# Window ranges packed into one word, slot fetches interleaved with scatters, and most of x loaded during the count matrix

### What does this kernel compute?

```python
# x: 3125 x 256; src, dst: 50000 edges, sorted by dst
x = x + gnn(layernorm(x), src, dst)     # three graph convolutions and a linear layer
x = x + ffn(layernorm(x))               # mixture of 8 experts, top 1, capacity 489

def conv(h, W, b):                      # norm = deg^-1/2 at both ends; a loop at each node
    m = (h @ W)[col] * norm[:, None]
    return segment_sum(m, row, n) + b   # followed by relu
# widths 256 -> 512 -> 512 -> 512, then 512 -> 256
def expert(e, buf):                     # buf: the tokens of expert e, 489 x 256
    return relu(buf @ w1[e] + b1[e]) @ w2[e] + b2[e]
# y of a token = its expert's row * its gate probability
```

### What does the change do?

`ranges` holds one word for each window, the first edge tile in the low 10 bits and the count above them. Both engines load 8 registers per block rather than 16 and take each word apart with register operations, VectorE with an AND and a shift, TensorE with a shift. The first 8 tiles of x are loaded on SyncE's queue during block 2 of the count matrix, into an area of their own; the remaining 17 are issued by SyncE after the degrees have come back, where ScalarE issued all of them when the last window was done. TensorE's filler products after the degrees go from 9 to 8 (two instructions each). In the last convolution the first two tiles of the residual x are issued before the head's weights. GpSimd fetches the rows of experts 0 and 1 at the start, and those of expert e+2 piece by piece, each behind the scatter of the same piece of expert e.

```diff
-        ranges = sb("ranges", [P, NW + WPT, 2], I32)
+        ranges = sb("ranges", [P, NW + WPT], I32)
...
+            dve.scalar_tensor_tensor(out=ranges[:, 0:NW], in0=n_i, scalar=float(1 << FIRST_BITS), in1=n_f,
+                                     op0=ALU.mult, op1=ALU.add).then_inc(ranges_set, 1)
...
-                dve.load(range_regs, ranges[0:1, bass.ds(d * WPT, WPT), :].rearrange("p w r -> p (w r)"))
+                dve.load(range_regs, ranges[0:1, bass.ds(d * WPT, WPT)])
...
-            def block(d, q, n_reg, first_reg):
+            def block(d, q, range_reg):
+                dve.reg_alu(first_reg, range_reg, (1 << FIRST_BITS) - 1, ALU.bitwise_and)
+                dve.reg_alu(n_reg, range_reg, FIRST_BITS, ALU.logical_shift_right)
...
-                pe.load(range_regs, ranges[0:1, bass.ds(d * WPT, WPT), :].rearrange("p w r -> p (w r)"))
-                n_of = [pe.snap(range_regs[2 * q], min_val=1, max_val=XT // MORE + 1) for q in range(WPT)]
+                pe.load(range_regs, ranges[0:1, bass.ds(d * WPT, WPT)])
                 for q in range(WPT):
-                    window(d, q, n_of[q])
+                    pe.reg_alu(range_regs[q], range_regs[q], FIRST_BITS, ALU.logical_shift_right)
+                    window(d, q, pe.snap(range_regs[q], min_val=1, max_val=XT // MORE + 1))
...
+                if d == 2:                       # SyncE, in the loop over blocks
+                    sp.wait_ge(t["pads_out"], 16)
+                    for i, (a, b) in enumerate(zip(CUTS, CUTS[1:NPIECE])):
+                        sp.dma_start(t["x_first"][:, a:b, :], io["x"][a * P:b * P, 0:P]
+                                     .rearrange("(t p) f -> p t f", p=P)).then_inc(h_landed[i], 16)
...
+            sp.wait_ge(win_ready, RING + NW)
+            sp.wait_ge(edges_in, 144)            # the degrees are back
+            a = CUTS[NPIECE - 1]
+            sp.dma_start(h_in[:, a:NT - 1, :], io["x"][a * P:(NT - 1) * P, 0:P]
+                         .rearrange("(t p) f -> p t f", p=P)).then_inc(h_landed[NPIECE - 1], 16)
+            sp.wait_ge(pads_set, 6)
+            sp.dma_start(h_in[0:LAST, NT - 1, :], io["x"][(NT - 1) * P:N, 0:P]).then_inc(h_landed[NPIECE - 1], 16)
...
-            act.wait_ge(win_ready, RING + NW)
-            for i, (a, b) in enumerate(zip(CUTS, CUTS[1:])):
-                full = min(b, NT - 1)
-                act.dma_start(h_in[:, a:full, :], io["x"][a * P:full * P, 0:P]
-                              .rearrange("(t p) f -> p t f", p=P)).then_inc(h_landed[i], 16)
-            act.wait_ge(pads_set, 6)
-            act.dma_start(h_in[0:LAST, NT - 1, :], io["x"][(NT - 1) * P:N, 0:P]).then_inc(h_landed[NPIECE - 1], 16)
...
+                    if layer == 2 and g == 0:    # ahead of wfc, bfc, gate_w, gate_b
+                        sp.dma_start(x2[:, 0:LT, :], io["x"][0:LT * P, :]
+                                     .rearrange("(t p) d -> p t d", p=P)).then_inc(group_landed[1], 16)
-                    if layer == 2 and 1 <= g <= NG:
+                    if layer == 2 and 2 <= g <= NG:
...
-            fetch(0)
+            for e in range(2):
+                for s in range(ST):
+                    fetch(e, s)
             pool.wait_ge(t["x_shown"], 16 * (NG + (LT > 1 and NT % LT == 0)))
             for e in range(NE):
-                if e + 1 < NE:
-                    fetch(e + 1)
                 for s in range(ST):
                     ...
                     ).then_inc(out_rows_out, 16)
+                    if e + 2 < NE:
+                        fetch(e + 2, s)
```

More of the change, by code:

```diff
@@ L55 @@
 MORE_BITS = 2
+FIRST_BITS = 10
 XT = ET_USED + 8
@@ L83 @@
 FMAX = float(np.finfo(np.float32).max)
-BUSY_BEFORE_ROOTS = (14, 9)
+BUSY_BEFORE_ROOTS = (14, 8)
 BUSY_BEFORE_PEAK = 9
@@ L123, in build @@
         t["pad_rows"] = t["work"][:, 13312:13312 + H]
+        t["x_first"] = t["work"][:, 14336 - CUTS[2] * P:14336].rearrange("p (t f) -> p t f", t=CUTS[2])
         for name, shape, dt in (
@@ L334, in _ @@
             pool.tensor_copy(ident16[:, :], ident[:, :]).then_inc(consts_set, 1)
-            pool.memset(ranges[:, NW:NW + WPT, :], 1).then_inc(consts_set, 1)
+            pool.memset(ranges[:, NW:NW + WPT], 1 + (1 << FIRST_BITS)).then_inc(consts_set, 1)
             pool.memset(ones_row, 1.0).then_inc(consts_set, 1)
@@ L403, in _ @@
             then(dve.tensor_scalar(n_i, n_f, float(GT), float(2 * MORE - GT - 1), ALU.max, ALU.add))
-            dve.tensor_scalar(ranges[:, 0:NW, 0], n_i, MORE_BITS, None,
-                              ALU.logical_shift_right).then_inc(ranges_set, 1)
+            then(dve.tensor_scalar(n_i, n_i, MORE_BITS, None, ALU.logical_shift_right))
             dve.wait_ge(consts_set, 10)
-            dve.scalar_tensor_tensor(out=ranges[:, 0:NW, 1], in0=lo_f, scalar=float(XT - KEYS), in1=side[:, 0:NW],
+            dve.scalar_tensor_tensor(out=n_f, in0=lo_f, scalar=float(XT - KEYS), in1=side[:, 0:NW],
                                      op0=ALU.min, op1=ALU.add).then_inc(ranges_set, 1)
+            dve.wait_ge(ranges_set, 2)
+            dve.scalar_tensor_tensor(out=ranges[:, 0:NW], in0=n_i, scalar=float(1 << FIRST_BITS), in1=n_f,
+                                     op0=ALU.mult, op1=ALU.add).then_inc(ranges_set, 1)
             then(dve.tensor_scalar(third_no, lo_f, float(XT - KEYS), float(GT), ALU.min, ALU.add))
@@ L417, in _ @@
             tile = dve.alloc_register("dve_edge_tile")
-            range_regs = [dve.alloc_register(f"dve_range_{n}") for n in range(2 * WPT)]
-            last_n, last_first = dve.alloc_register("dve_last_n"), dve.alloc_register("dve_last_first")
+            range_regs = [dve.alloc_register(f"dve_range_{q}") for q in range(WPT)]
+            last_range = dve.alloc_register("dve_last_range")
+            n_reg, first_reg = dve.alloc_register("dve_n"), dve.alloc_register("dve_first")
             dve.reg_mov(more, 0)
@@ L464, in _ @@
                 for q in range(WPT - 1):
-                    block(d, q, range_regs[2 * q], range_regs[2 * q + 1])
-                dve.reg_mov(last_n, range_regs[2 * WPT - 2])
-                dve.reg_mov(last_first, range_regs[2 * WPT - 1])
+                    block(d, q, range_regs[q])
+                dve.reg_mov(last_range, range_regs[WPT - 1])
                 statistics(d)
                 load_ranges(d + 1)
-                block(d, WPT - 1, last_n, last_first)
+                block(d, WPT - 1, last_range)
             dve.wait_ge(stats_set, NT)
@@ L574, in _ @@
             more = pe.alloc_register("pe_more")
-            range_regs = [pe.alloc_register(f"pe_range_{n}") for n in range(2 * WPT)]
+            range_regs = [pe.alloc_register(f"pe_range_{q}") for q in range(WPT)]
             pe.reg_mov(more, 0)
@@ L650, in convolutions, with source @@
         h_first = work[:, 12736:12736 + CUTS[1] * P].rearrange("p (t f) -> p t f", t=CUTS[1])
+        x_first = t["x_first"]
+        def source(n, i):
+            a, b = CUTS[i], CUTS[i + 1]
+            if n == 0 and i < NPIECE - 1:
+                return x_first[:, a:b, :]
+            return h_first if n in first[1:3] and i == 0 else h_in[:, a:b, :]
         assert 9600 + N <= 12736 and 12736 + CUTS[1] * P <= 13312
@@ L797, in _ @@
                         load_aggregates(g)
-                    if layer == 2 and 1 <= g <= NG:
+                    if layer == 2 and g == 0:
+                        sp.dma_start(x2[:, 0:LT, :], io["x"][0:LT * P, :]
+                                     .rearrange("(t p) d -> p t d", p=P)).then_inc(group_landed[1], 16)
+                    if layer == 2 and g == 0:
+                        sp.dma_start(wfc, io["L0_gnn_Wfc"].rearrange("(k p) n -> p k n", p=P)).then_inc(heads_landed, 16)
+                        sp.dma_start(bfc, io["L0_gnn_bfc"].rearrange("(o n) -> o n", o=1)
+                                     .to_broadcast([P, D])).then_inc(heads_landed, 16)
+                        sp.dma_start(gate_w, io["L0_ffn_gate_w"].rearrange("(k p) e -> p k e", p=P)).then_inc(heads_landed, 16)
+                        sp.dma_start(gate_b, io["L0_ffn_gate_b"].rearrange("(o e) -> o e", o=1)
+                                     .to_broadcast([P, NE])).then_inc(heads_landed, 16)
+                    if layer == 2 and 2 <= g <= NG:
                         if g == NG:
@@ L808, in _ @@
                                          .rearrange("(t p) d -> p t d", p=P)).then_inc(group_landed[g % 3], 16)
[L809 to L815, removed]
                     if layer == 2 and 3 <= g < 5:
@@ L926, in _ @@
                             for tile in range(a, b):
-                                last = dve.tensor_scalar(h_in[:, tile, :], h_in[:, tile, :], mean_var[:, tile, 0:1],
+                                row = source(n, i)[:, tile - a, :]
+                                last = dve.tensor_scalar(row, row, mean_var[:, tile, 0:1],
                                                          rstd[:, tile:tile + 1], ALU.subtract, ALU.mult)
```

(15 more changed lines are left out.)

### What does the profiler show before the change?

The page is one execution under the profiler, slowest core; times in us unless marked ns, Lnnn a source line. Parts: engine busy times, 40 slices in busy tenths (PEclk is TensorE's granted clock), DMA queues, the critical chain, the costliest instruction groups (busy, mean ns, idle before and its releaser), DMA issues. The chain is left out here.

```text
span 1493.6 us, 23748 instructions
## 1 busy us (share of the span) xinstructions
PE 1372.6 (92%) x7302; PEld 839.4 (56%) x7303; DVE 683.8 (46%) x1895; ACT 495.1 (33%) x888; POOL 201.0 (13%) x231
## 2 busy tenths in 40 slices
PE   3887777769999999999999999999999997799998
PEld 1232222235555655555558755555557886798987
DVE  7999888855002611010104411010105777577775
ACT  3347999941002411010104311010103333155462
POOL 2000000000001200000014200000004332334342
PEclk9999999989999999999999999999999999799999
DMA  0113444441113722010317431110318442145451
GB/s 19 36 51 80 100 100 100 100 98 43 49 47 103 208 91 74 13 43 0 111 39 208 123 118 41 46 43 0 105 40 271 135 132 88 58 133 169 135 167 48
DMA packets 131615, 133.10 MB, mean 89 GB/s; under 512 B 11797, under 2 KB 123538, under 8 KB 130395
## 3 DMA queue, kind: packets, MB, share of 16 engines
q1 hardware_dynamic: 123989, 121.29, 27.5%
q0 software_dynamic: 4096, 8.56, 1.8%
q10 hardware_dynamic: 3462, 2.39, 0.7%
HBM read 69.07 MB, written 46.58 MB: 77 GB/s over the span
## 5 line engine op out<-in xcount | busy, mean ns | idle before, releaser
L1187 PE MATMUL banks<-AT,work 128*128 (+2 forms) x2254 | 430.5, 352 | 0.0
L1187 PEld LDWEIGHTS banks<-AT,work 128*128 (+1 forms) x2254 | 219.0, 97 | 210.3
L579 PE MATMUL win_ps<-work 128*128 128x391 f16 x776 | 191.5, 346 | 62.4 <-DVE work L424 32.0
L889 DVE TENSOR_SCALAR work<-banks,scale 128x446 f32<-128x446 f32 x30 | 20.5, 682 | 467.7 <-PE banks L1193 345.4
L1204 PE MATMUL banks<-AT,work 128*128 128x446 f16 (+1 forms) x1050 | 199.0, 352 | 0.0
L1009 ACT ACTIVATE work<-banks,scale 128x447 f32<-128x447 f32 (+1 forms) x40 | 25.3, 633 | 512.9 <-PE banks L1193 360.7
L424 DVE TENSOR_SCALAR work<-work 128x391 f16<-128x391 f16 x676 | 185.1, 323 | 0.1
L579 PEld LDWEIGHTS win_ps<-work 128*128 128x128 f16 x776 | 69.6, 115 | 157.6 <-DVE work L424 72.5
L1204 PEld LDWEIGHTS banks<-AT,work 128*128 128x128 f16 x1050 | 102.0, 97 | 96.5
L862 POOL TENSOR_TENSOR agg_lo<-work,agg_hi 128x512 fp32r<-128x512 f32 (+3 forms) x75 | 81.0, 1082 | 538.1 <-ACT agg_hi L1026 538.1
L541 ACT ACTIVATE work<-win_ps 128x391 f16<-128x391 f32 x200 | 100.5, 502 | 81.7 <-PE win_ps L579 81.7
(11 more groups left out here) (232 smaller groups left out, 1685.1 us busy)
## 6 DMA issues: line engine op xcount, KB each, us to landing
AT<-work SPq DMA_DIRECT2D x200, 97.8 KB, 3.4
AT<-in_L_ffn_w SPq DMA_DIRECT2D x16, 1024.0 KB, 5.7
h_dram<-work SPq DMA_DIRECT2D x48, 256.0 KB, 2.6
work<-agg_dram SPq DMA_DIRECT2D x24, 512.0 KB, 4.3
agg_dram<-work SPq DMA_DIRECT2D x40, 223.0 KB, 2.7
work<-h_dram SPq DMA_DIRECT2D x8, 1088.0 KB
agg_dram<-work SPq DMA_DIRECT2D x30, 223.5 KB, 3.1
rows_dram<-AT SPq DMA_DIRECT2D x24, 256.0 KB
```

The lines of the kernel that those rows point to most:

```text
L579: return pe.matmul(win_ps[:, q % WBUF, 0:SC], dst_hot, src_hot[:, 0:SC], start=first, stop=last, skip_group_check=True)
L1187: pe.matmul(banks[:, c, 0:CS[c + 1] - CS[c]], parts[n % 2][:, part, bass.ds(d, 1), :].rearrange("p a f -> p (a f)"), AT[:, bass.ds(d, 1), ...
```

### How fast was the old version?

| what | value |
|---|---|
| time, median of 3 runs | 1494.42 us (1493.97 to 1495.18) |
| the profiled execution's own time | 1495.36 us, span 1493.6 us |
| busy: TensorE | 1372.6 us, 92% of the span |
| busy: VectorE, ScalarE, GpSimd | 683.8, 495.1, 201.0 us |
| 100 to 200 us (count matrix): TensorE, VectorE, ScalarE busy | 79.69, 91.38, 81.03 us of 100 |
| 200 to 300 us (count matrix): the same | 77.89, 86.94, 90.70 us of 100 |
| 310 to 340 us (end of the matrix, first layer's start): TensorE busy | 20.31 us of 30 |
| 1330 to 1480 us (experts): TensorE busy | 145.92 us of 150 |

### What happened to the run time?

The edit saved 0.59% of the run time.

The changed kernel takes 1485.9 us (median of 5 runs, 1484.24 to 1488.16) against 1494.83 us for the kernel before, timed beside it: a ratio of 0.9941, with a 95% interval of 0.9927 to 0.9956, 9 us less. The profiled execution took 1485.69 us, its span is 1484.0 us.

The account below looks back on a forecast made before the run. The prediction held that in four places TensorE waits for something the change shortens; savings of 7 + 5 + 2 + 4 = 18 us gave 1477 us, range 1468 to 1487, with faster at 0.93.

Parts of the forecast that it names:

- four terms: Savings forecast at the count matrix, 7 us, the end of the matrix, 5, the last convolution, 2, and the experts, 4.
- The count matrix: Count matrix blocks: TensorE's shorter register load saves some 12 us, its shifts cost 5 us, VectorE's extra operations hide; net 7 us.
- The estimate for a load of eight words: TensorE's register load per count-matrix block: about 840 ns for 8 words, estimated from 1318 ns for 16 and 418 for one.
- The allowance of 5 us for TensorE's shift: Count matrix, 200 windows: register operations take about 60 ns each and perhaps half of them show, costing 5 us.
- the strongest way to slower: Count matrix: TensorE's shift costs 100 ns or more per window, load nearly all fixed latency; 1500 us; slower overall 0.03.
- The end of the matrix: Degrees re-read without x loads in the queues: 4.5 us off the chain to the roots, shorter filler 0.4 us.
- The experts: Experts: fetching each piece behind its scatter starts three of four pieces earlier, removing 4 us of TensorE's 5.9 us waits.
- The last convolution: Last convolution: ScalarE waited 8.3 us for x behind the head's weights; TensorE's resulting loss of about 2 us goes.
- The three terms outside the matrix: Forecast savings at the end of the matrix, 5 us, in the last convolution, 2 us, and in the experts, 4 us.

### Why was the prediction wrong?

The change gained 9 us where 18 had been forecast (1477 us, 1468 to 1487 allowed): the time lies inside that range, but the size of the gain is half of the forecast, and one of its four terms had the wrong sign.

**The count matrix: forecast 7 us less, measured 4.3 us more.** The forecast took 12 us off for TensorE's shorter register load and added 5 for TensorE's shift; for VectorE it said that its shorter load and its two more register operations per window hide behind its queue. That last step failed. The AND took 40 ns per window and the fused operation that holds the shift 178 ns, where 58 ns of register work had stood; the trace before already showed VectorE busy 87 to 91 us of 100 in this stage, so there was little to hide behind. They hide only in every other window: one with three wide one-hots keeps its 1.03 us, one with two goes from 0.81 us to 0.91 and 0.98. Four kernels that differ only in how the two engines get their words, each with the rest of the change, show it ("block" is the distance from block to block late in the stage; the last column is the start of the last window's copy):

| TensorE loads per block | VectorE loads per block | time | block | last copy |
|---|---|---|---|---|
| 16 words | 16 words | 1480.7 us | 9.36 us | 319.92 us |
| 8 words, and shifts | 16 words | 1475.7 us | 9.00 us | 313.75 us |
| 16 words | 8 packed words, taken apart | 1486.4 us | 9.45 us | 325.81 us |
| 8 packed words, and shifts | 8 packed words, taken apart (the changed kernel) | 1485.9 us | 9.58 us | 324.89 us |

So VectorE's taking apart of the word is the cause of the loss. With TensorE's load short in both, it makes the matrix end 11.1 us later (313.75 to 324.89) and the kernel 10 us slower, 9 by the ratios to the kernel before (0.9881 and 0.9941, intervals apart). What was forecast for TensorE is nearly there, 6.2 us of 7 (319.92 to 313.75), but only where VectorE is left alone; the time of the whole kernel shows 3.4 us of it by the ratios and 5.0 by the medians. With VectorE taking words apart, TensorE's short load gives 0.9 us.

**TensorE's load and its shift.** The estimate for a load of eight words, 840 ns, was too high: it took 593 ns in the changed kernel, 700 and 758 in the two with TensorE alone in the short form. The allowance of 5 us for TensorE's shift, and the strongest way to slower, which was that shift at 100 ns or more, were aimed at the wrong engine. At 93 ns per window on TensorE, with VectorE as before, blocks took 9.00 us, and 9.02 us with a shift by zero that took 36 ns; the times, 1475.7 and 1474.1 us, have overlapping intervals.

Why a late block of the changed kernel, 9.58 us, is longer than the 9.45 us of the kernel in which only VectorE takes the word apart, although TensorE's load is shorter in it, no run shows. The traces show where: ahead of a block's last window VectorE idles 0.74 us in the changed kernel and about 0.6 in the other. The other kernel loses its time earlier: an early load of x for the statistics starts 3.3 us later in it (144.52 against 141.18 us), the last one only 0.9 us later (314.51 against 313.61). The times of the two do not differ beyond their spread.

**The end of the matrix: forecast 4.9 us, measured 6.7 us.** The reason was right. The small store of the degrees took 6.76 us while the loads of x were in flight and 1.38 us with them out of the way, and with the loads alone put back the store took 6.6 us again and the kernel 1493.2 us. The full 5.4 us did not reach the chain, since the product that turns the degrees now waits for the filler products ahead of it; from the last copy of a window to that product it is 4.5 us, what had been forecast. The filler behind it was forecast to give 0.4 us and gave 2.2. What came on top is the clock: the filler behind that product ran at a granted clock of 0.50 before and of 1.00 after. The profile's sums over the stretch of that filler, in the kernel before and in the kernel after (length, busy TensorE, weight loads, VectorE, ScalarE, GpSimd, then the granted clock, DMA share and GB/s):
```profile
331.80:336.00 4.20, 4.20 (x19) 3.92 (x18) 1.24 (x6) 0.23 (x1) 0.00 (x0) 0.50 0.00 0
```
```profile
331.50:333.70 2.20, 2.10 (x17) 1.88 (x17) 1.24 (x6) 0.23 (x1) 0.00 (x0) 1.00 0.86 233
```
0.50 is the level of 1.2 GHz, 1.00 that of 2.4. Before, TensorE had idled 4.82 us for the degrees ahead of this filler; after, it had not idled. The filler's 4.21 us became 2.05 (18 instructions before, 16 after), and the engines leave the stage when it is done. With the loads of x put back, TensorE idled 4.54 us again and the 16 instructions took 3.45 us.

**The experts: forecast 4 us, measured 4.5 us** between the traces, and about 5 us when the order of the fetches alone was put back (1490.8 us). TensorE's waits for fetched rows fell from 5.9 us in total to 0.7: here the wait read from the trace was the time, nearly one to one.

**The last convolution: forecast 2 us, about 2.6 us** (from the last products with the matrix, 1120.0 before and 1116.9 after, to the first turn of a tile, 1130.5 and 1124.8). ScalarE's longest wait for x fell from 8.3 to 3.3 us. No run undid this part alone, but the traces split the 2.6 us, and most of it is luck with the clock. From the first product with the weights there to the first turn of a tile, in the kernel before, in the changed one, and in the one with two words for each window on both engines:
```profile
1122.26 0.47 PE L1226 MATMUL banks<-w_hi,agg_hi 128*128 128x512 f32 x1 [1.95 <-POOL agg_lo L862]
1130.48 0.66 PE L1127 MATMUL banks<-ident,work 128*128 128x128 f32 x4 [0.88 <-ACT work L1106]
```
```profile
1119.24 0.47 PE L1250 MATMUL banks<-w_hi,agg_hi 128*128 128x512 f32 x1 [1.95 <-POOL agg_lo L885]
1124.78 0.60 PE L1151 MATMUL banks<-ident,work 128*128 128x128 f32 x4
```
```profile
1114.85 0.59 PE L1246 MATMUL banks<-w_hi,agg_hi 128*128 128x512 f32 x1 [1.95 <-POOL agg_lo L881]
1122.00 0.60 PE L1147 MATMUL banks<-ident,work 128*128 128x128 f32 x4
```
This took 8.22 us before, at a mean granted clock of 0.77 up to a wait of 0.88 us for ScalarE; 5.54 us in the changed kernel, at 1.00; and 7.15 us in the third, which also loads x early, at 0.76 and without the wait. So the order of the loads is worth 1.1 us and the clock the other 1.6. Of the eight kernels of the experiments, all with the early loads, six show 7.1 to 7.2 us here and two 5.5, behind an idle time of 1.95 us in each; why the clock falls in some and not in others, no run shows.

The three terms outside the matrix came to 14 us against 11 forecast, 1.6 of it by the clock of the last convolution. The whole miss is the matrix.

### What carries over to other kernels?

Fewer words in a register load are a gain on the engine that waits for the load, and operations that take a packed word apart are a cost on each engine that has to do them, once per use: weigh them engine by engine, and give each engine its own neighbouring words rather than one packed word for both (eight counts for TensorE and sixteen words for VectorE gave 1474.1 us). An engine that is busy nine tenths of a stage hides little work of its sequencer, here that of every other window; take its distance from one window to the next as the measure, not its busy time. And a small transfer on the critical chain should not share the queues with a bulk load that could have gone earlier (6.76 us with it, 1.38 without).

### What did the runs show of the hardware?

- A load of registers from SBUF took 405 to 426 ns on VectorE for one word. The medians of the kernels are 592 to 758 ns (TensorE) and 598 to 702 ns (VectorE) for eight neighbours, 1107 to 1323 ns for sixteen, and 2191 ns (TensorE) and 2086 ns (VectorE) for eight words that lay two apart. Eight words that lie apart cost more than sixteen neighbours. The Trainium skill, page "DMA: Bandwidth & Descriptors", section "Latency and other measured facts", gives a floor of about 600 ns for `tensor_load`; one word here was under it, and the measurement decides.
- A register operation is not one price: a bare AND took 40 ns on VectorE and 36 on TensorE, while the fused operation that holds the shift by ten took 88 ns on TensorE and 178 ns on VectorE; what else the two fused operations hold, the trace does not show. The Trainium skill, page "Advanced Engine Details and Errata", section "Clock Domains", puts VectorE's sequencer at 0.96 GHz and TensorE's at 1.2 on this chip; the two bare operations agree with it in direction, though they differ by a tenth and not by a quarter.
